# Four of 28 chunks of x[dst] gathered from x itself during the counting of src, their codes read by one-hot products

### Which function is being tuned?

```python
edge_index = jnp.stack([src, dst])
h = jnp.maximum(_layernorm(x, axis=-1), 0.0)
# layer 0: row = src, col = dst
diff = h[dst] - h[src]
x = x + segment_sum(edge_weight[:, None] * diff, src, num_segments=N)
h = jnp.maximum(_layernorm(x, axis=-1), 0.0)
# layer 1: attention over the edges of one src
e = leaky_relu(a_src[:, src] + a_dst[:, dst] + fc_b)      # 4 heads
att = segment_softmax(e, src)
x = x + segment_sum(att * hp[:, dst, :], src).mean(heads) + bias
# layer 2: an MLP on [x[src], x[dst], edge_attr], segment_max over dst
# layer 3: degree-normalised sum over dst of x[src]
```

### What does the change do?

For the last four chunks (columns 336 to 391, `LATE` to `T`) GpSimd gathers the rows of dst from x itself, without a code, straight into their place in `HD`, as soon as ScalarE has copied both halves of x out of `HD`; this runs during the counting of src. The loop of gathers from `x1_table` keeps 24 chunks. The x rows of the four chunks are stored to `x2_table` from `HD` in one transfer, and normalised in place after the counting of dst. Their codes are read from a table of codes in on-chip memory, held as two float16 parts of 128 x 784: in each of the first 14 dst chunks, VectorE makes one-hots of the two digits of dst for four columns, TensorE transposes the high ones and multiplies them with both parts of the table, ScalarE copies the transposes between the two, and VectorE picks out the code by a product with the low one-hot. `aug_table`, the src stage and all behind it stay as they are, but for the values that semaphores are compared with.

```diff
         primer = then(xs_flat, [16, F])
+        EARLY = 4 * C
+        LATE = T - EARLY
+        BT = LATE // (2 * C)
+        code_hi = over(hd_flat, 16 * C * F, [P, ROWS], F16)
+        code_lo = then(hd_flat, [P, ROWS], F16)
+        read_hi = [then(hd_flat, [P, HI], F16) for _ in range(4)]
+        read_lo = [then(hd_flat, [P, LO], F16) for _ in range(4)]
+        readT = [then(hd_flat, [P, HI], F16) for _ in range(4)]
+        dig_hi, dig_lo = (then(hd_flat, [P, EARLY]) for _ in range(2))
+        dig_hi4, dig_lo4 = (then(hd_flat, [P, 4]) for _ in range(2))
+        read_junk = [tab2[:, j * LO:(j + 1) * LO] for j in range(4)]
+        assert taken[0] <= LATE * F
+
         x_half = HD
         with ExitStack() as early:
             def eb(name, shape, dt=F32):
...
             sems("node_loaded"), sems("node_used"), sems("node_ready"), sems("node_stored"))
         nodes_done, row8_ready, out_written = sem("nodes_done"), sem("row8_ready"), sem("out_written")
+        early_in, early_stored = fix_got, spare_clear
         G4_GROUPS = [(0, 4), (4, 8), (8, 12), (12, 16), (16, 20), (20, 22), (22, 24), (24, 26), (26, 27), (27, 28)]
         GROUPS = [(0, 4), (4, 8), (8, 12), (12, 14)]
         SCORE_UNITS = [(c, c + 2) for c in range(0, CHUNKS - 2, 2)] + [(CHUNKS - 2, CHUNKS - 1), (CHUNKS - 1, CHUNKS)]
...
                     t = c * C + j
                     gather(got[b][:, j * width:(j + 1) * width], table, rows[:, t:t + 1]).then_inc(got_in[b], 16)
+            pool.wait_ge(x_half_used, 2)
+            for t in range(LATE, T):
+                gather(HD[:, t, :], x, dst_i[:, t:t + 1]).then_inc(early_in, 16)
             pool.wait_ge(codes_stored, 16)
-            for c in range(CHUNKS):
+            for c in range(2 * BT):
                 gather_chunk(c, c // 2, x1_table[0:NP, :], RW, dst_i)
             pool.wait_ge(aug_stored, 16)
             gather(head_row[:, :], aug_table, dst_i[:, 0:1]).then_inc(head_in, 16)
             for c in range(CHUNKS + 2):
                 if c < CHUNKS:
-                    gather_chunk(c, TURNS + c // 2, aug_table, RW, src_i)
+                    gather_chunk(c, BT + c // 2, aug_table, RW, src_i)
                 if c >= 2:
                     k, b = c - 2, c % 2
                     pool.wait_ge(put_ready[b], k // 2 + 1)
...
                 sp.dma_start(dv[:, bass.ts(c, C), :],
                              put[b][:, 0:C * F].rearrange("p (c w) -> p c w", w=F)).then_inc(d_stored[b], 16)
+            sp.wait_ge(early_in, 16 * EARLY)
+            sp.dma_start(dv[:, LATE:T, :], HD[:, LATE:T, :]).then_inc(early_stored, 16)
             with sp.Fori(0, T // (2 * DH) + 1) as i:
                 for b in range(2):
                     store_heads(b, i * 2 + b)
             sp.wait_ge(aug_ready, 1)
             sp.dma_start(aug_table.rearrange("(p r) w -> p (r w)", p=P), xs_flat).then_inc(aug_stored, 16)
-            with sp.Fori(T // (2 * DH) + 1, TURNS) as i:
+            with sp.Fori(T // (2 * DH) + 1, BT) as i:
                 for b in range(2):
                     store_heads(b, i * 2 + b)
...
                     nc.scalar.activation(std[:, 0:n], var[:, 0:n], ACT.Sqrt).then_inc(std_ready, 1)
-            with act.Fori(0, TURNS) as i:
-                for b in range(2):
-                    take(act, x_there[b])
-                    take(act, d_stored[b], 16)
-                    nc.scalar.activation(put[b][:, 0:C * F].rearrange("p (c w) -> p c w", w=F),
-                                         got[b][:, :].rearrange("p (c w) -> p c w", w=RW)[:, :, 0:F],
-                                         ACT.Copy).then_inc(x_copied[b], 1)
-                    root(C)
+            def copy_rows(b):
+                take(act, x_there[b])
+                take(act, d_stored[b], 16)
+                nc.scalar.activation(put[b][:, 0:C * F].rearrange("p (c w) -> p c w", w=F),
+                                     got[b][:, :].rearrange("p (c w) -> p c w", w=RW)[:, :, 0:F],
+                                     ACT.Copy).then_inc(x_copied[b], 1)
+                root(C)
+
+            with act.Fori(0, EARLY // 8):
+                for b in range(2):
+                    for j in range(4):
+                        take(act, hot_turned)
+                        nc.scalar.activation(readT[j], hotT_half[j % 2], ACT.Copy, scale=4.0).then_inc(hotT_ready, 1)
+                    copy_rows(b)
+            with act.Fori(EARLY // 8, T // (2 * DH) + 1):
+                for b in range(2):
+                    copy_rows(b)
+            root(C, EARLY // C)
+            with act.Fori(T // (2 * DH) + 1, BT):
+                for b in range(2):
+                    copy_rows(b)
             def turn_hots():
...
                     nc.tensor.matmul(J_ps[q][:, 0:LO2], zeros16[:, :], iota_row[:, 0:LO2], start=True, stop=True,
                                      skip_group_check=True)
+            def offsets():
+                take(pe, totals_ready)
+                nc.tensor.matmul(y_ps[:, 0:1], before32[:, :], total[:, :], start=True, stop=True).then_inc(offset_ready, 1)
+
             def count_keys(turns, n):
                 clear_counts()
                 with pe.Fori(0, turns) as i:
...
                 t = nc.tensor.matmul(hid_ps[:, P + 2 * h:P + 2 * h + 2], w_wide[:, h, :, :].rearrange("o c f -> o (c f)"),
                                      fcw_sb[:, :], start=True, stop=True, skip_group_check=True)
             t.then_inc(u_ready, 1)
-            count_keys(T // (2 * DH) + 1, 2 * DH)
+
+            def read_codes():
+
+                for j in range(4):
+                    take(pe, hot_ready)
+                    if j >= 2:
+                        take(pe, hotT_ready)
+                    for q in range(4):
+                        t = nc.tensor.transpose(hotT_half[j % 2][:, q * P:(q + 1) * P],
+                                                read_hi[j][:, q * P:(q + 1) * P], ident16[:, :])
+                    t.then_inc(hot_turned, 1)
+                take(pe, hotT_ready, 2)
+                for j in range(4):
+                    take(pe, past_free)
+                    for n, (table, q) in enumerate((t, q) for t in (code_hi, code_lo) for q in range(4)):
+                        t = nc.tensor.matmul(past[j], readT[j][:, q * P:(q + 1) * P], table[:, q * LO:(q + 1) * LO],
+                                             start=(n == 0), stop=(n == 7), skip_group_check=True)
+                    t.then_inc(past_ready, 1)
+
+            def count_hots(g0, n):
+                for g in range(g0, g0 + n):
+                    pe.wait_ge(hist_hot, g + 1)
+                    for q in range(2):
+                        t = nc.tensor.matmul(J_ps[q][:, 0:LO2], hot_hi[g % 4][:, q * P:(q + 1) * P],
+                                             hot_lo[g % 4][:, :], start=False, stop=True, skip_group_check=True)
+                    t.then_inc(hist_free, 1)
+
+            clear_counts()
+            with pe.Fori(0, EARLY // 8):
+                for b in range(2):
+                    read_codes()
+                    count_hots(b * DH, DH)
+                pe.sem_inc(hist_hot, -2 * DH)
+            with pe.Fori(EARLY // 8, T // (2 * DH) + 1):
+                count_hots(0, 2 * DH)
+                pe.sem_inc(hist_hot, -2 * DH)
+            offsets()
             clear_counts()
...
             link(v.tensor_tensor(code_n, tab1[:, :], node_n, ALU.add))
             dve.wait_ge(x_half_used, 2)
             dve.sem_inc(codes_ready, 1)
+            link(v.tensor_scalar(code_hi, code_n, 0.25, None, ALU.mult))
+            link(v.scalar_tensor_tensor(out=code_lo, in0=code_n, scalar=0.25, in1=code_hi, op0=ALU.mult,
+                                        op1=ALU.subtract))
             dve.wait_ge(consts_load, 16 * 11)
...
                                          hid_ps[:, P + 2 * h + side:P + 2 * h + side + 1], None, ALU.mult))
             link(v.tensor_copy(tab3[:, 0:T], dst_i[:, :]))
             divide(tab3[:, 0:T])
+            link(v.tensor_scalar(dig_lo, div_r[:, LATE:T], 1.0, None, ALU.mult))
             histogram_digits(hiD, loD)
+            late_hi, late_m = hiD[:, LATE:T], div_m[:, LATE:T]
+            link(v.scalar_tensor_tensor(out=dig_hi, in0=late_m, scalar=float(P), in1=late_hi, op0=ALU.mult, op1=ALU.add))
+            link(v.tensor_scalar(late_m, late_hi, float(P), None, ALU.is_ge))
+            link(v.scalar_tensor_tensor(out=dig_hi, in0=late_m, scalar=float(P), in1=dig_hi, op0=ALU.mult, op1=ALU.add))
             dve.wait_ge(codes_stored, 16)
             link(v.tensor_scalar(XS[:, :, F], start_n, 1.0, None, ALU.mult))
             chain_end()
...
             for b in range(2):
                 dve.sem_inc(d_stored[b], 16)
             half = T // (2 * DH) + 1
-            with dve.Fori(0, half) as i:
+
+            def read_hots(c):
+
+                link(v.tensor_scalar(dig_hi4, dig_hi[:, bass.ds(c * 4, 4)], 1.0, None, ALU.mult))
```

(50 more changed lines are left out.)

### Where does the old version spend its time?

One profiled execution on the slowest core, in us unless ns is written; L12 is line 12 of the kernel. 1 busy time (PEld: TensorE's weight loads), 2 busy tenths in 40 slices (PEclk: granted clock), 3 DMA queues, 4 the chain that ended last, 5 costly groups with the idle time before them and its releaser, 6 DMA issues. The chain is left out here.

```text
span 4677.3 us, 43633 instructions
## 1 busy us (share of the span) xinstructions
PE 1653.5 (35%) x11155; PEld 1272.9 (27%) x11155; DVE 2692.8 (58%) x7385; ACT 836.9 (18%) x1563; POOL 3218.9 (69%) x3175
## 2 busy tenths in 40 slices
PE   6825532555555552431115454166553000000000
PEld 1212212555554552331115454144442000000000
DVE  8957764888888886852234342177775666661000
ACT  1001102333333331100001111044442111100000
POOL 0057777777777775577754777777775777767777
PEclk9967766877787786555555555556666555555555
DMA  7031141111111113201100000111111222210000
GB/s 255 15 126 26 28 147 39 40 40 40 40 43 40 40 41 112 103 14 14 15 11 18 26 25 24 26 51 53 53 53 40 59 59 59 59 33 13 13 13 12
DMA packets 152704, 224.32 MB, mean 48 GB/s; under 512 B 57562, under 2 KB 130098, under 8 KB 149938
## 3 DMA queue, kind: packets, MB, share of 16 engines
q1 hardware_dynamic: 47490, 154.53, 9.4%
q0 software_dynamic: 101008, 54.93, 6.8%
q10 hardware_dynamic: 4032, 12.85, 0.7%
HBM read 127.04 MB, written 111.09 MB: 51 GB/s over the span
## 5 line engine op out<-in xcount | busy, mean ns | idle before, releaser
L398 POOL DMA_INDIRECT XS<-x_table,idx_i x784 | 825.3, 1053 | 246.5 <-issue 243.2
L398 POOL DMA_INDIRECT got<-x_table,dst_i x392 | 384.0, 980 | 381.2 <-DMA x_table<-XS 250.2
L401 POOL DMA_INDIRECT x_table<-put,row_i x392 | 394.2, 1006 | 193.1 <-issue 123.4
L398 POOL DMA_INDIRECT XS<-x2s_table,kept x392 | 417.0, 1064 | 124.3 <-issue 124.3
L398 POOL DMA_INDIRECT got<-aug_table,src_i x392 | 403.4, 1029 | 129.9 <-issue 119.2
L401 POOL DMA_INDIRECT pay_table<-put,XS x392 | 400.9, 1023 | 119.5 <-issue 119.5
L401 POOL DMA_INDIRECT out_dram<-XS,kept x392 | 376.6, 961 | 150.0 <-issue 127.2
L915 PE MATMUL J_ps<-hot_lo,hot_hi 128*128 128x392 f16 x1584 | 363.2, 368 | 246.2 <-DVE hot_lo L1363 246.2
L947 PE MATMUL J_ps<-XS 128*128 128x196 f16 x1584 | 185.0, 281 | 439.1 <-PEq L351 438.9
L1101 DVE TENSOR_REDUCE sums<-XS 128x28 f32<-128x896 f32 (+1 forms) x113 | 108.8, 962 | 351.7 <-DMA XS<-x_table,idx_i 332.4
L947 PEld LDWEIGHTS J_ps<-XS 128*128 128x128 f16 x1584 | 156.2, 110 | 455.4 <-issue 450.1
(11 more groups left out here) (394 smaller groups left out, 4933.8 us busy)
## 6 DMA issues: line engine op xcount, KB each, us to landing
XS<-key_rows SPq DMA_DIRECT2D x99, 256.0 KB
x_table<-XS SPq DMA_DIRECT2D x1, 14112.0 KB, 36.8
aug_table<-XS SPq DMA_DIRECT2D x1, 14112.0 KB, 38.0
HD<-in_x_dram SPq DMA_DIRECT2D x2, 6272.0 KB, 21.5
x_table<-in_x_dram SPq DMA_DIRECT2D x1, 12544.0 KB, 54.2
XS<-x_table,idx_i POOLq DMA_INDIRECT x784, 2.3
XS<-x_table SPq DMA_DIRECT2D x28, 448.0 KB, 3.2
out_dram<-XS ACTq DMA_DIRECT2D x28, 448.0 KB, 2.5
```

Of the source, the lines that this page charges most:

```text
L398: return pool.indirect_dma_start(dest, None, table, bass.IndirectOffsetOnAxis(ap=rows, axis=0))
L401: return pool.indirect_dma_start(table, bass.IndirectOffsetOnAxis(ap=rows, axis=0), data, None)
```

### How long did it take before?

| | before |
|---|---|
| time, median of 3 (lowest to highest) | 4691.02 us (4686.94 to 4694.65) |
| the profiled execution's own time | 4679.12 us |
| its span | 4677.3 us |
| busy: GpSimd / VectorE / TensorE / ScalarE | 3218.9 / 2692.8 / 1653.5 / 836.9 us |
| gathers of x_table by dst | 392, 980 ns each; idle before them 381.2 us, of which 250.2 for the stored codes |
| GpSimd's waits for VectorE up to the end of the src stage | 7.2 us, 8.5 us and 10.8 us, once each |
| VectorE's wait for the last scatters of payload | 30.5 us, once |
| granted TensorE clock, mean | 0.624 |

### What was expected?

GpSimd's run of gathers was the bound, 73 us the most to gain; with the aug_table store 32 us later, the src stage starts about 28 us earlier, less some loss 25 us, giving 4666 us, range 4638 to 4687 us.

### Did it help?

New time over old: 0.9892, so faster.

The changed kernel takes 4637.93 us (median of 4 runs, 4631.71 to 4642.58) against 4688.98 us for the kernel before on the same chip: ratio 0.9892, 95% interval 0.9878 to 0.9905, so 51 us less. The profiled execution took 4638.3 us by its span.

The account below looks back on a forecast made before the run.

Parts of the forecast that it names:

- the side: Whole kernel: chances 0.80 for faster by over 0.2%, 0.13 for within 0.2%, 0.07 for slower by over 0.2%.
- What bounds the stage: Dst gathers before the src stage: GpSimd never rests; an earlier src start for GpSimd and VectorE ends the kernel equally earlier.
- What the gathers cost elsewhere: Counting of src: the 56 moved gathers cost nothing, since GpSimd idles there and nobody waits for their output.
- VectorE's price for a reading: Counting loop of dst: reading codes costs VectorE about 4.3 us, digits and a drain included, in each of 14 chunks.
- What the waits absorb: Counting loop: some 38 us of waits, 2 per chunk, absorb 2 of each 4.3; aug_table store 32 us later, at 694.
- Behind the store: After the aug_table store: about 18 us of normalisation before chunk 20; chunks 22 and 23 gathered from about 717 to 755.
- The way to the slower side: Readings in 14 chunks: VectorE also waits 3 us or more for TensorE and ScalarE; store about 736 us, end about 4705.
- a loss that did not come: From the src stage's start to the end: about 28 us earlier, less some loss, leaves 25 us.

### Why was the prediction right on the side and wrong on the size?

The main cause of the measured 51 us is that 56 indirect gathers are no longer in GpSimd's queue between the stored codes and the src stage. Before, GpSimd issued 392 of them there, one every 1.31 us on average, and both the payload transfers and the rank steps of the src stage started behind the last. With everything that the change adds kept, but all 28 chunks gathered from the table again, the kernel took 4693.74 us against 4674.87 us for the kernel before on that chip (ratio 1.0035); with the 56 gathers out of the queue the ratio is 0.9892. The shorter queue, together with the late normalisation that comes with it, is thus worth 0.9892 / 1.0035 = 0.986, about 66 us, and the rest of the change costs about 16 us of it. The two ratios are from two chips, and by their intervals the 66 us are uncertain by about 9 us either way.

- **What bounds the stage.** The prediction took GpSimd's run of gathers as the bound and said that an earlier start of both engines would carry through to the end. It did: the head row and the rank steps start 49.7 us earlier, and the load behind the src stage 52.8 us earlier.
- **What the gathers cost elsewhere.** It put their new place, the counting of src, at zero. They run from 80.77 us to about 161 us, and the first gather from the table starts at 265.52 us, 2.0 us earlier than before.
- **VectorE's price for a reading: right as a net figure.** The forecast was 4.3 us in each of 14 chunks. Measured: the loop and its tables take 15.6 us longer and the waits for gathers inside it shrink by 44.1 us, together 59.7 us, or 4.3 us for each reading. This is net of a gain that the forecast had not counted: the stretches in which VectorE makes the one-hots of dst took 199.8 us over the 20 chunks instead of 204.4 us, so the readings themselves cost nearer 4.6 us each.
- **What the waits absorb: the step that failed.** The prediction allowed 2 us in each of the 14 chunks with a reading, 28 us, and so had the aug_table store 32 us later, at 694 us. But the waits inside the loop were 47.1 us and not 38. The prediction had taken the longest wait, 20.5 us, for the first, which is 18.8 us (the longest is that for chunk 21, behind the loop), and had put about 85 us behind the loop, where 77.1 us lie. And the six chunks without a reading gave theirs too, since gathers that had run ahead during the readings were already there for them. 44.1 us were absorbed instead of 28. This one term is 16 of the 22 us by which the start of the src stage was missed; with the first gather 2.0 us earlier the store came 13.6 us later, at 675.97 us, and not 32.
- **Behind the store.** It expected 18 us of late normalisation ahead of chunk 20 and GpSimd held for it. The four take 17.2 us (676.20 to 693.37 us), and GpSimd waits 14.63 us. The rest was 4 us too long: head row 57.3 us after the store's issue, with 61 forecast. Not all of the 14.63 us is the price of the normalisation: with it moved behind chunk 20 the head row came only 7.0 us earlier, at 726.30 us, because GpSimd then waited 9.54 us ahead of chunk 23 for the buffer of chunk 21, whose rows land late during the store of aug_table.
- **What it left out: the gathers become slower.** They last 1020 ns instead of 980, 13.4 us over 336. With the readings left out (and the late codes set to node numbers) they last 992 ns and the kernel takes 4612.54 us, ratio 0.9867; with all 28 chunks in the queue and the readings kept, 392 gathers take 401.2 us instead of 384.0 and the kernel is 0.35% slower than before. This loss is not why the forecast missed: the forecast was too slow, and the loss makes the kernel slower. It had VectorE and not GpSimd set the end of the dst stage, and had it too late.
- **The cause of the slower gathers.** In the kernel with the long queue, VectorE's one-hots alone brought them to 393.6 us (ratio 1.0019), and TensorE's and ScalarE's part alone to 400.6 us (1.0028). In the latter the granted clock of the loop rose from 0.72 to 0.82, and VectorE's pairs of one-hots came every 0.43 us for all 20 pairs of a chunk in 11 of the 20 chunks; in the kernel before no unbroken run has more than 12. Of the gathers that start between 284 and 640 us, 43 of 264 lasted 1.3 us or more, against 7 of 276 before and 19 of 270 with VectorE's one-hots alone, where no run has more than 13; 0.94 us is the usual time. That the gathers grow with the length of the unbroken runs, and the runs with the clock, is read from the traces; no run changed either alone. The Trainium skill (SBUF — State Buffer, "Who interferes with whom") says that a `tensor_scalar` in a two-port mode locks GpSimd out of a port pair that the two share, and that GpSimd is then starved of the port time in which it makes the descriptors of its transfers. The traces agree in part: gathers of 1.41 us, 0.47 us over the usual time, stand among dense one-hots, but others among them last 0.94 us, and no run here shows the port itself.
- **The way to the slower side** was VectorE stalling 3 us in each reading for the other two engines. It hardly stalled: its waits for TensorE's counting were 4.7 us in the whole loop, and those ahead of picking the codes 4.1 us. Its waits ahead of the reciprocal, which needs ScalarE's root, rose from 17.2 to 21.1 us. Together that is 13 us, less than 1 us for each reading.

The predicted 4666 us was thus 28 us too slow: about 22 us in the start of the src stage, 3 us deducted as a loss that did not come, and 3 us won between the start of the src stage and its end (49.7 to 52.8 us). Nearly 2 us of that were lost again behind it, and 2 us lie in the time before, 4691.02 us in the forecast and 4688.98 us in the comparison. The waits that absorb the new work were the mis-sized term; with the measured 13.6 us in place of 32 for the store's delay the same sum gives 4648 us.

### What carries over to other kernels?

Slack that a queue leaves in one engine is a sum over the whole loop when the queue runs ahead: added work draws on all of it, also on that of later turns, so compare the added work with the total of the waits and not turn by turn. When work moves off a queue of GpSimd, count issues times the start-to-start time (here 1.31 us as a mean, 1.25 us undisturbed) and then look at which buffer the remaining issues wait for, and at the wait that comes next when this one goes: here the late normalisation ahead of chunk 20 held them for 14.63 us, and moving it brought only 7.0 us, since the next buffer was late too. Price work on other engines also by what it does to GpSimd's issues, by a run that adds the work and leaves the queue as it was.

### What did the hardware show that was not expected?

- A gather of 128 rows mostly lasts 0.94 us. Inside a long unbroken stream of 16-bit one-hots many last 1.41 us, with starts 1.71 us apart instead of 1.25; in the kernel before, where no run of pairs is longer than 12, only a few do (7 of the 276 gathers of its loop take 1.3 us or more, against 19 of 270 with VectorE's part of the readings added and 43 of 264 with TensorE's and ScalarE's part).
- With more work on TensorE and ScalarE the kernel's other engines interfered more: with TensorE's and ScalarE's part of the readings alone, VectorE has no new one-hots in the loop, yet GpSimd's 392 gathers take 16.6 us longer (384.0 to 400.6 us). The same one-hot pairs run at 0.65 us where the granted clock is 0.50, after the first six of a chunk, and at 0.43 us where it is 1.00.
- Gathers issued during a large store arrive late. The last gather of chunk 21 was issued at 681.88 us, 6 us after the store of aug_table (14,112 KB, 37.2 us to landing); VectorE could read the chunk only at 705.97 us, 24 us later, as this line of the changed kernel's timeline shows:

```profile
705.97 0.62 DVE L1172 TENSOR_REDUCE sums<-got 128x14 f32<-128x448 f32 x1 [7.68 <-DMA got<-x_table,dst_i]
```

  The Trainium skill (DMA: Bandwidth & Descriptors, "Issuing engines are not separate DMA queues") says that transfers of all issuing engines run on the same 16 DMA engines and interleave. The 24 us between the issue and this read agree with that; with the late normalisation and the readings left out the last gather of this chunk was likewise issued 6 us after the store and its rows could be read 25 us later.
